# Last query product of an attention head with high and low weights side by side

### What is the reference?

```python
q_hk  = (hidden_q @ Wq.T).reshape(Bv, Sv, H, K)
q_big = jnp.einsum('bshk,hkq->bshq', q_hk, w_kc_q)            # 384 wide
q_big = _apply_rope(q_big, sin_q[None, :, None, :], cos_q[None, :, None, :])
q_r   = jnp.einsum('bshq,hqr->bhsr', q_big, W_qr)             # 384 -> 64
k_r   = jnp.einsum('bld,hdr->bhlr', kv_r, W_kr)
scores = jnp.einsum('bhsr,bhlr->bhsl', q_r, k_r)
```

### Which lines change?

Chain c takes its weights as `[high 64 | low 64]` columns of one stationary operand, so two matmuls a contraction tile (by the high and by the low queries) replace three. The result has the product with high weights on partitions 0 to 63 and that with low weights on 64 to 127; their sum is the query. ScalarE rounds the upper rows and copies the rounded rows to the other half; VectorE makes the rest of the upper rows and then adds the lower rows, on one half of the partitions alone (the other half of the low queries is zeroed once at the start by GpSimd). `W_qr` is loaded once instead of twice, and its rounding and subtraction stand in instructions of their own.

```diff
-    wr = pair("wr", [P, 2 * CQ])
-    wr_in = sb("wr_in", [P, 2 * CQ])
+    wr = pair("wr", [P, CQ])
+
+    wc = sb("wc", [P, QT, 2, R], F32R)
+    wr_in = sb("wr_in", [P, CQ + QT * R])
...
+            nc.gpsimd.memset(f32(qc[0][1][R:P]), 0.0).then_inc(ident_ready, 1)
+            pool.wait_ge(ident_ready, 1)
+            nc.gpsimd.memset(f32(qc[1][1][0:R]), 0.0).then_inc(ident_ready, 1)
+            pool.wait_ge(ident_ready, 2)
             nc.gpsimd.memset(ident[:], 0.0).then_inc(ident_zero, 1)
...
-                pool.wait_ge(wr_hi, n + 1)
-                low(wr[1][:], wr_in[:], wr[0][:]).then_inc(wr_lo, 1)
+                pool.wait_ge(wr_hi, n * 2 + 1)
+                low(wr[1][:], wr_in[:, 0:CQ], wr[0][:]).then_inc(wr_lo, 1)
+                pool.wait_ge(wr_hi, n * 2 + 2)
+                low(wc[:, :, 1, :], wc_in, wc[:, :, 0, :]).then_inc(wr_lo, 1)
...
             def chain_c(n):
                 pe.wait_ge(rope_mult, n * 3 + 3)
+                pe.wait_ge(wr_lo, n * 2 + 2)
                 for m in range(QT):
                     if m != 1:
                         pe.wait_ge(rope_lo, n * 3 + max(2, m + 1))
-                    w = [t[:, CQ + m * P:CQ + (m + 1) * P] for t in wr]
-                    mm = split_product(item_bank[:], w, [t[:, m, :] for t in qr], m == 0, m == QT - 1)
+                    w = wc[:, m].rearrange("p a r -> p (a r)")
+                    nc.tensor.matmul(item_bank[:], w, qr[0][:, m, :], start=m == 0, stop=False)
+                    mm = nc.tensor.matmul(item_bank[:], w, qr[1][:, m, :], start=False, stop=m == QT - 1)
                 mm.then_inc(qc_ready, 1)
...
-                    pe.wait_ge(qc_lo, at.n + 1)
+                    pe.wait_ge(qc_hi, at.n * 2 + 2)
+                    pe.wait_ge(qc_lo, at.n * 2 + 2)
...
+            def queries_hi(n, p):
+                act.wait_ge(qc_ready, n + 1)
+                hi(qc[p][0][0:R], item_bank[0:R]).then_inc(qc_hi, 1)
+                act.wait_ge(qc_hi, n * 2 + 1)
+                hi(qc[p][0][R:P], f32(qc[p][0][0:R])).then_inc(qc_hi, 1)
...
                 if after:
-                    act.wait_ge(qc_ready, n + 2)
-                    hi(qc[1 - at.p][0][:], item_bank[:]).then_inc(qc_hi, 1)
+                    queries_hi(n + 1, 1 - at.p)
                 exps(3)
...
+            def queries_lo(n, p):
+                own = slice(p * R, (p + 1) * R)
+                dve.wait_ge(qc_hi, n * 2 + 1)
+                low(q_rest[R:P], item_bank[0:R], qc[p][0][0:R]).then_inc(qc_lo, 1)
+                dve.wait_ge(qc_lo, n * 2 + 1)
+                nc.vector.tensor_tensor(qc[p][1][own], item_bank[R:P], q_rest[R:P], ALU.add).then_inc(qc_lo, 1)
...
                 if after:
-                    dve.wait_ge(qc_hi, n + 2)
-                    low(qc[1 - at.p][1][:], item_bank[:], qc[1 - at.p][0][:]).then_inc(qc_lo, 1)
+                    queries_lo(n + 1, 1 - at.p)
```

More of the change, by code:

```diff
@@ L37 @@
 LN_EPS, RMS_EPS = 1e-5, 1e-6
-WK = D + 2 * CQ
+WK = D + CQ + QT * R
 LK = L + 1
@@ L133, in attention @@
     wq = (wq_hi, sb("wq_lo", [P, D], F32R))
-    wr = pair("wr", [P, 2 * CQ])
-    wr_in = sb("wr_in", [P, 2 * CQ])
+    wr = pair("wr", [P, CQ])
+    wc = sb("wc", [P, QT, 2, R], F32R)
+    wr_in = sb("wr_in", [P, CQ + QT * R])
+    wc_in = wr_in[:, CQ:].rearrange("p (m r) -> p m r", r=R)
     wk = [pair(f"wk{p}", [P, C]) for p in (0, 1)]
@@ L153, in attention @@
     fold_in = sb("fold_in", [P, C + D])
+    qc_lo0 = sb("qc0_lo", [P, S], F32R)
     with ExitStack() as shared:
         xn = [over(shared, f"xn{p}", [P, D]) for p in (0, 1)]
-    qc0 = pair("qc0", [P, S])
+    qc0 = sb("qc0_hi", [P, S], F32R), qc_lo0
     new_keys = pair("new_keys", [P, CH])
+    q_rest = sb("q_rest", [P, S])
     kvl = pair("kvl", [P, LT, C])
@@ L244, in load_rotary @@
                 if before is not None:
-                    sp.wait_ge(wr_lo, before)
+                    sp.wait_ge(wr_lo, 2 * before)
                 sp.dma_start(wr_in[:], one(w_first, h)[:, D:WK]).then_inc(wr_loaded, 16)
@@ L323, in _ @@
             batches(sp, load_weights)
-            sp.wait_ge(qc_lo, B * H)
+            sp.wait_ge(qc_lo, B * H * 2)
             for place, src, arrived in expert_inputs:
@@ L436, in chain_b @@
                 if m == 0:
-                    pe.wait_ge(wr_lo, n + 1)
+                    pe.wait_ge(wr_lo, n * 2 + 1)
                     pe.wait_ge(qa_lo, n + 1)
@@ L667, in batch @@
                 heads_of(pe, b, head, first, last)
-            pe.wait_ge(ident_ready, 1)
+            pe.wait_ge(ident_ready, 3)
             batches(pe, batch)
@@ L720, in rotary_weights_hi @@
                     act.wait_ge(qc_ready, n)
-                hi(wr[0][:], wr_in[:]).then_inc(wr_hi, 1)
+                hi(wr[0][:], wr_in[:, 0:CQ]).then_inc(wr_hi, 1)
+                hi(wc[:, :, 0, :], wc_in).then_inc(wr_hi, 1)
+            def queries_hi(n, p):
[3 more added lines that the diff above has]
+                hi(qc[p][0][R:P], f32(qc[p][0][0:R])).then_inc(qc_hi, 1)
             def context_hi(n, half):
@@ L851, in batch @@
                 hi(kvl[0][:], kv_r[:]).then_inc(kv_hi, 1)
-                act.wait_ge(qc_ready, n0 + 1)
-                hi(qc[0][0][:], item_bank[:]).then_inc(qc_hi, 1)
+                queries_hi(n0, 0)
                 first_keys_hi(n0, 0, 3, score_bank[:, 3])
@@ L1125, in batch @@
                 low(qr[1][:, 2, :], straight[:, 2, :], qr[0][:, 2, :]).then_inc(rope_lo, 1)
-                dve.wait_ge(qc_hi, n0 + 1)
-                low(qc[0][1][:], item_bank[:], qc[0][0][:]).then_inc(qc_lo, 1)
+                queries_lo(n0, 0)
                 first_keys_lo(n0, b, 0, 3, score_bank[:, 3])
@@ L1131, in batch @@
                 heads_of(dve, b, head, first, last)
-            dve.wait_ge(ident_ready, 1)
+            dve.wait_ge(ident_ready, 3)
             pad_keys()
@@ L1759, in _layout @@
     wq = a["L0_xattn_Wq"].reshape(H, K, KD, P).transpose(0, 3, 2, 1).reshape(H, P, D)
-    twice = lambda w: np.concatenate([w, w], axis=-1)
-    qr = twice(a["L0_xattn_W_qr"][:, order, :]).reshape(H, QT, P, 2 * R).transpose(0, 2, 1, 3).reshape(H, P, CQ)
+    qr = a["L0_xattn_W_qr"][:, order, :].reshape(H, QT, P, R).transpose(0, 2, 1, 3).reshape(H, P, QT * R)
     kr = a["L0_xattn_W_kr"]
```

### What did one profiled run look like?

The page is one execution under the profiler, slowest core; times in us unless marked ns, Lnnn a source line. Parts: engine busy times, 40 slices in busy tenths (PEclk is TensorE's granted clock), DMA queues, the critical chain, the costliest instruction groups (busy, mean ns, idle before and its releaser), DMA issues. The chain is left out here.

```text
span 2594.3 us, 45555 instructions
## 1 busy us (share of the span) xinstructions
PE 2381.6 (92%) x14696; PEld 2133.8 (82%) x14696; DVE 1998.8 (77%) x3989; ACT 1626.0 (63%) x4177; POOL 905.4 (35%) x737
## 2 busy tenths in 40 slices
PE   5999999987999999977999999979999999967976
PEld 3889899975899999966999999858999999865854
DVE  5888888877888888867888888867888888755445
ACT  3766666664777777646777777647677777552333
POOL 1333333312433333302333333313333333232443
PEclk8999999998999999988999999979999999957988
DMA  3222222212222222122222222212222221263766
GB/s 121 67 61 63 63 66 67 59 61 82 57 57 57 57 57 57 39 76 66 57 57 57 57 57 57 79 45 57 58 57 59 58 58 50 111 228 121 240 202 211
DMA packets 116095, 208.28 MB, mean 80 GB/s; under 512 B 15828, under 2 KB 59224, under 8 KB 113816
## 3 DMA queue, kind: packets, MB, share of 16 engines
q1 hardware_dynamic: 109608, 182.53, 23.7%
q0 software_dynamic: 5680, 18.62, 2.5%
q10 hardware_dynamic: 576, 4.19, 0.4%
HBM read 128.15 MB, written 31.20 MB: 61 GB/s over the span
## 5 line engine op out<-in xcount | busy, mean ns | idle before, releaser
L675 ACT ACTIVATE eT_hi<-turn_bank 128x512 fp32r<-128x512 f32 (+1 forms) x1024 | 485.6, 514 | 308.2 <-PE turn_bank L485 304.8
L866 DVE TENSOR_TENSOR eT_lo<-turn_bank,eT_hi 128x512 fp32r<-128x512 f32 (+1 forms) x1024 | 570.2, 583 | 121.7 <-ACT eT_hi L675 119.0
L985 DVE TENSOR_REDUCE mx<-score_bank 128x1 f32<-128x402 f32 (+1 forms) x1024 | 554.4, 567 | 102.1 <-PE score_bank L470 101.3
L747 ACT ACTIVATE e<-score_bank,nmax 128x402 f32<-128x402 f32 (+1 forms) x1024 | 592.0, 595 | 11.6 <-DVE nmax L990 11.6
L485 PE MATMUL turn_bank<-ident,e 128*128 128x128 f32 (+1 forms) x3328 | 465.9, 274 | 14.6 <-DVE eT_lo L866 13.5
L469 PE MATMUL score_bank<-kr,qc_hi 128*128 128x402 f32 (+1 forms) x1024 | 403.1, 394 | 31.9 <-ACT e L747 9.4
L485 PEld LDWEIGHTS turn_bank<-ident,e 128*128 128x128 f32 (+1 forms) x3328 | 389.5, 140 | 46.5 <-issue 11.3
L337 POOL TENSOR_TENSOR wr_lo<-wr_in,wr_hi 128x768 fp32r<-128x768 f32 x64 | 118.1, 1845 | 842.3 <-ACT wr_hi L675 842.3
L470 PE MATMUL score_bank<-kr,qc_lo 128*128 128x402 f32 (+1 forms) x1024 | 356.7, 348 | 0.0
L357 POOL TENSOR_TENSOR straight<-straight,turned_q 128x512 f32<-128x512 f32 x180 | 230.4, 1294 | 216.4 <-DVE turned_q L876 216.4
L337 POOL TENSOR_TENSOR qr_lo<-straight,qr_hi 128x512 fp32r<-128x512 f32 x188 | 241.2, 1298 | 67.4 <-ACT qr_hi L675 65.9
(11 more groups left out here) (213 smaller groups left out, 4199.6 us busy)
## 6 DMA issues: line engine op xcount, KB each, us to landing
wr_in<-in_w_first SPq DMA_DIRECT2D x64, 384.0 KB, 3.4
kr<-new_keys_hi SPq DMA_DIRECT2D x168, 100.5 KB, 2.2
kr<-new_keys_lo SPq DMA_DIRECT2D x168, 100.5 KB, 2.2
wq_in<-in_w_first SPq DMA_DIRECT2D x64, 256.0 KB, 2.6
wo_in<-wo_scratch SPq DMA_DIRECT2D x48, 256.0 KB, 2.7
h_scratch<-h SPq DMA_DIRECT2D x39, 256.0 KB, 2.8
early_ew<-in_expert_w SPq DMA_DIRECT2D x8, 1024.0 KB, 12.4
kr<-new_keys_hi SPq DMA_DIRECT2D x56, 99.0 KB, 2.2
```

Source lines behind the costliest of these rows:

```text
L675: return nc.scalar.activation(out, in_, ACT.Copy)
L747: nc.scalar.activation(e32[:, lo:lo + width], score_bank[:, c, 0:width], ACT.Exp, bias=nmax[:, at.p, t:t + 1], accum_out=sums[:, at.p, t, ...
L866: return nc.vector.tensor_tensor(out, full, f32(high), ALU.subtract)
L985: nc.vector.tensor_reduce(mx[:, c:c + 1], score_bank[:, c, 0:CHUNKS[c][2]], AX.X, ALU.max).then_inc(max_part, 1)
```

### How fast was the old version?

| what | value |
|---|---|
| median of 3 runs | 2591.81 us (2590.31 to 2595.57) |
| profiled execution, its own time | 2596.24 us |
| span of that profile | 2594.3 us, mean granted TensorE clock 0.952 |
| TensorE matmul busy | 2381.6 us (92%) |
| VectorE busy | 1998.8 us (77%) |
| ScalarE busy | 1626.0 us (63%) |
| GpSimd busy | 905.4 us (35%) |

### What was expected?

The prediction took a chain of TensorE, ScalarE and VectorE to the low queries, tied with the outputs, as the limit. It summed 2591.8 + 2.6 (hand-over) + 1 (memsets) = 2595.4 us, range 2585 to 2605.

### What happened to the run time?

Run time stayed within half a per cent, up by 0.49%.

The changed kernel takes 2603.96 us (median of 8 runs, 2599.3 to 2607.86), the kernel before beside it 2591.42 us (8 runs). The ratio is 1.0049, 95% interval 1.0038 to 1.0061: slower by about 12.5 us.

A forecast was written before the change was run, and what follows sets the result against it.

The forecast's parts named there:

- the paths of outputs and queries tie: End of a head: low queries done and last output matmul ending both at 1043.11 us, so fewer matmuls alone give nothing.
- the whole 0.69 us would become idle time in front of the score: TensorE, each head: the three saved matmuls, 0.69 us, become idle time before the next head's first score.
- a 64-partition operation of VectorE takes as long as a 128-partition one: VectorE's added 64x512 operation: 0.68 to 0.69 us, no less than 128x512; 0.73 us with the wait for the first.
- this lengthening of 0.04 us: Query chain before each score: 0.69 us of matmuls off, 0.73 us of VectorE added; 64 x 0.04 = 2.6 us slower.
- ScalarE's second copy moves nothing: Between rounding and last exponentials: the copy takes about 0.6 us but starts 0.69 us earlier, so it costs nothing.
- GpSimd's memsets cost about 1 us at the start: Kernel start: two memsets now precede the identity matrix, perhaps 1 us, once.
- The slower side: Hand-over between VectorE's operations and to TensorE costs 0.2 us a head: 2605.6 us; slower by over 0.2% had chance 0.34.
- the likeliest case: Whole kernel: no change of note, within 0.2% of the kernel before, chance 0.50.

### Why the kernel is slower, and what of the prediction held

**The main cause.** The change takes 0.69 us of matmuls from each of 64 heads, but the two operations that it adds, ScalarE's second copy and VectorE's second operation, lengthen the hand-over of the queries (from the end of the last query product to the next head's first score) by a little more than that. So the score starts no sooner, and TensorE idles in front of it. With both operations left out the kernel took 2571.0 us instead of 2604.0: they cost the 33 us between a kernel that is 21 us faster than the one before and one that is 12.5 us slower. Left out singly they gave about 11 us (VectorE's, ratio 1.0007 against 1.0049) and nothing (ScalarE's, 1.0044), because the low queries and the first exponential, which frees the score's bank, end within 0.1 us of each other (1049.27 and 1049.20 us in one head): whichever remains holds the score.

**Why slower and not level.** Two parts, told apart by leaving out half of the key transfers in both kernels: the gap between them shrank from 12.7 to 4.9 us.

- *The hand-over, 4.9 us.* From the start of the last query product to the next score the two traces show, in the first and last batches (whose instructions are written out, "unrolled"), mostly 3.64 to 3.71 us before and 3.70 to 3.73 us after; in the two batches that run in a loop 3.73 us (odd heads) and 3.94 us (even) before, 3.86 and 4.06 us after. In the pair with half of the transfers this adds up to 2.2 us over 30 unrolled heads and 3.9 us over 30 looped ones, near the 4.9 us. Not in this sum are the first heads of the four batches and the stretches in front of them, which differ by about 2 us between traces of kernels that are alike there.
- *Late key transfers, 7.8 us, uncertain by some 4 us.* In both kernels some transfers of keys land late, those beside which a packet of queue 8 fetched instructions, and the score starts 0.2 to 0.3 us after the last one lands, whenever the outputs end. In the kernel before, the packet of the four late heads began within 0.2 us of the last query product's start and the last transfer landed 4.2 to 4.4 us after it; in the changed kernel it began 2.4 to 2.6 us after it in five of the six, and the last transfer landed after 4.6 to 5.1 us. Why the fetch comes at another time is not shown. TensorE idled 1.2 us at the longest of these waits before; now that its outputs end after 3.2 us instead of 3.6 us and the transfers land later, it idles up to 2.2 us.
- *The clock behind the waits, part of the same 7.8 us.* After three waits for late transfers, of 1.87 to 2.16 us, the granted clock fell to its lower level, half of the full one, and eight transposes took 1.91 us instead of 1.04. A fourth fall came in front of the second head of a batch, after 2.31 us, where no transfer was late. Each fall made its head 1.5 to 1.6 us longer. In the one pair of traces the late scores, measured against ordinary heads, cost 6.9 us after and 3.5 us before, and the three falls behind late transfers 3 x 1.6 = 4.8 us more, 8.2 us together. With half the transfers left out there was no late score, and the clock stayed up. The Trainium skill, page "TensorE: Matmul & The Clock Gate", section "Part 1: The HAM clock gate", says that the clock has two rates and takes the half rate when the engine has been idle. The trace agrees in that, with 0.65 granted on average in the 3.6 us behind one such wait and 1.00 behind an ordinary one; but three other idle times of that trace, of 2.17, 2.31 and 2.17 us, had no fall behind them.

That the fetch delays the transfer was read from their coincidence (the last transfer landed 3.71 to 5.14 us after the start of the last query product in the 14 even heads with such a packet, 3.38 to 3.48 us in the 42 without); no run took a fetch away. How the 7.8 us divide between the late starts and the clock was not measured apart from the one pair of traces.

**Point by point.**

- *That the paths of outputs and queries tie, so that saved matmuls give nothing alone:* right for the kernel as changed, where TensorE's idle time in front of the score grew by 0.56 us in one head, from 0.13 to 0.69 us, and the score came no sooner. That the whole 0.69 us would become idle time in front of the score was a little too much: some 0.2 us of it went ahead of the outputs. Once the two added operations were gone, the fewer matmuls gave 21 us.
- *That a 64-partition operation of VectorE takes as long as a 128-partition one:* right, 0.68 and 0.69 us against 0.69 us, and the low queries came 0.02 to 0.04 us later in a head, as forecast (0.04 us).
- *That this lengthening of 0.04 us is what the score sees, 2.6 us in all:* too small. The score also starts later after the low queries than before, by 0.05 us in the unrolled batches (0.10 us in place of 0.05) and by 0.1 us in the looped ones (0.24 us in place of 0.13). The hand-over cost 4.9 us.
- *That ScalarE's second copy moves nothing:* half right. The first exponential moved by 0.1 us only, but the copy puts it level with the low queries, so that a shorter VectorE path alone would have won just 11 us.
- *That GpSimd's memsets cost about 1 us at the start:* 0.1 us. The identity was ready 1.2 us later, but the first query matmul started at 22.66 us instead of 22.56.
- *The rest of the 12.7 us:* not in the sum. The forecast looked at ordinary heads only; it did not ask what happens in heads whose transfers are late. The slower side that it named, 0.2 us a head and 2605.6 us, came within 2 us of the median, but by luck: for more than half of the time the mechanism was another, a few heads that lost 1 to 3 us each.

The 2604.0 us lie inside the range, 1 us from its end, and outside the likeliest case (within 0.2%). The forecast was 3.6 us slower, the measurement 12.5 us: the mechanism in an ordinary head was right and its size too small, and that the range also held the late transfers is luck.

### What carries over to other kernels?

Before taking work from the front of a chain, list everything that ends with that work and check which of it the next stage waits for: here low queries, first exponential and outputs ended within 0.2 us of each other before the change, and six matmuls for nine helped only once two other operations were gone. Even then the even heads ran into the next limit, the key transfers, which land 3.4 us after the last query product starts. Where an engine's saved time becomes idle time, look also at the rare heads: a late transfer holds the score in either kernel, but the pause in front of it is longer now, and the clock can fall behind it. Fewer busy microseconds on the busiest engine are worth nothing if the operations that replace them run in the open.

### What did the runs show of the hardware?

- An instruction fetch of 0.02 MB beside four key transfers of 99 KB went with one of them landing 1.7 us later (3.9 us after its issue instead of 2.2).
- An operation of VectorE on 64 partitions took as long as one on 128: 0.68 and 0.69 us against 0.69 us for 512 columns.
- Of seven idle times of 1.87 to 2.31 us between the starts of the batches in one trace, four had a fall of TensorE's granted clock behind them, and each fall cost 1.5 to 1.6 us.
- In the looped batches of the changed kernel the first score starts 0.24 us after the low queries in odd heads and 0.44 us in even ones, where two more waits stand behind that for the queries; in unrolled batches it is 0.10 us in both. With half the transfers left out it is the same (4.05 us after chain c in even looped heads), so it is not the transfers. With both added operations left out it is 0.24 us in odd looped heads too, though the outputs end after the low queries there (3.20 and 3.02 us after chain c), so it does not take an idle TensorE. Waits on counts that are computed in a loop seem to cost about 0.1 us each, an estimate from these figures; no run took one away, and the cause of the longer step from the low queries to the score in the changed kernel stays open.
